# PSUM banks by stage, transposes ahead of the bank wait, and reordered loads in a pre-LayerNorm transformer layer on 8 cores

**Profiler page.** The page is one execution under the profiler, slowest core; times in us unless marked ns, Lnnn a source line. Parts: engine busy times, 40 slices in busy tenths (PEclk is TensorE's granted clock), DMA queues, the critical chain, the costliest instruction groups (busy, mean ns, idle before and its releaser), DMA issues.

```text
span 2272.7 us, 34129 instructions; the slowest of 8 cores (2229.1 to 2272.7 us)
## 1 busy us (share of the span) xinstructions
PE 2111.6 (93%) x13600; PEld 1195.0 (53%) x13600; DVE 871.6 (38%) x943; ACT 833.1 (37%) x1038; POOL 75.0 (3%) x124
## 2 busy tenths in 40 slices
PE   1779999999999999898799999999999999999998
PEld 1445757666666757454354544545545455454553
DVE  2425554545454545563223223223232222322322
ACT  3534545555555555451330321403313123031230
POOL 1100000000000000122000000000000000000000
PEclk9989999999999999999999999999999999999999
DMA  7429231130303020522520211101102011010113
GB/s 199 138 40 183 40 75 31 27 56 2 57 1 57 2 38 2 218 93 93 204 70 1 70 42 31 68 14 66 47 28 70 15 56 56 16 69 28 48 36 129
DMA packets 21024, 142.97 MB, mean 63 GB/s; under 512 B 2816, under 2 KB 2944, under 8 KB 11136
## 3 DMA queue, kind: packets, MB, share of 16 engines
q1 hardware_dynamic: 15120, 97.52, 12.2%
q0 software_dynamic: 5024, 42.99, 9.3%
q10 hardware_dynamic: 720, 0.19, 0.0%
HBM read 159.57 MB, written 23.07 MB: 80 GB/s over the span
## 4 chain that ended last, share of the span: by engine, by line
PE 89%; DVE 3%; DMA 3%; issue 3%; ACT 1%; SPq 0%; POOL 0%; DVEq 0%; ACTq 0%; POOLq 0%
PE HALF L721 33%; PE HALF L772 17%; PE PJ L644 14%; PE PJ L627 10%; PE PJ L609 4%; PE TP L567 4%; PE SC L661 2%; PE OP L675 2%; DMA XT_l<-x_full 2%; DVE KS_l L831 1%; DMA GUD_l<-u_blob 1%; DVE VS_l L842 1%; DVE YT_l L815 1%; ACT XHF_l L936 1%; PE TP L555 1%
## 5 line engine op out<-in xcount | busy, mean ns | idle before, releaser
L721 PE MATMUL HALF<-YF_l,GD_l 128*128 128x448 bf16 x2016 | 393.0, 353 | 9.0 <-ACT GD_l L1008 9.0
L721 PE MATMUL HALF<-YF_l,UD_l 128*128 128x448 bf16 x2016 | 391.7, 352 | 0.0
L772 PE MATMUL HALF<-DDG_l,HBUF_l 128*128 128x512 bf16 x1792 | 388.1, 379 | 0.0
L644 PE MATMUL PJ<-XHF_l,W_l 128*128 128x512 bf16 (+1 forms) x1536 | 364.2, 375 | 18.3 <-DVE KS_l L831 9.8
L971 ACT COPY PS_l<-TP 128x512 bf16<-128x512 bf16 (+3 forms) x400 | 217.1, 548 | 353.2 <-PE TP L567 347.2
L721 PEld LDWEIGHTS HALF<-YF_l,GD_l 128*128 128x128 bf16 x2016 | 197.5, 98 | 194.8 <-issue 11.3
L721 PEld LDWEIGHTS HALF<-YF_l,UD_l 128*128 128x128 bf16 x2016 | 197.3, 98 | 184.1
L906 DVE SCALAR_TENSOR_TENSOR HBUF_l<-HALF,USC,SIG_l 128x896 bf16<-128x896 f32 x64 | 73.7, 1151 | 559.5 <-PE HALF L721 550.3
L772 PEld LDWEIGHTS HALF<-DDG_l,HBUF_l 128*128 128x128 bf16 x1792 | 175.3, 98 | 211.0
L1015 ACT ACTIVATE SIG_l<-HALF,GSC 128x896 f32<-128x896 f32 x64 | 64.5, 1007 | 602.1 <-PE HALF L721 602.1
L627 PE MATMUL PJ<-W_l,XHF_l 128*128 128x256 bf16 x2048 | 251.3, 274 | 5.8 <-DVE KS_l L831 2.7
(11 more groups left out here) (49 smaller groups left out, 1007.7 us busy)
## 6 DMA issues: line engine op xcount, KB each, us to landing
GUD_l<-u_blob SPq DMA_DIRECT2D x64, 768.0 KB, 4.2
W_l<-f_blob POOLq DMA_DIRECT2D x24, 1024.0 KB, 9.5
XT_l<-x_full SPq DMA_DIRECT2D x16, 1024.0 KB, 7.4
wo_bf<-f_blob POOLq DMA_DIRECT2D x1, 8192.0 KB, 50.8
WO_l<-wo_bf SPq DMA_DIRECT2D x4, 2048.0 KB, 8.4
YT_l<-x_full SPq DMA_DIRECT2D x7, 1024.0 KB, 5.0
y_res<-YT_l SPq DMA_DIRECT2D x7, 1024.0 KB, 4.3
YS_l<-y_res SPq DMA_DIRECT2D x7, 1024.0 KB, 11.1
```

Of the source, the lines that this page charges most:

```text
L644: mm = e.matmul(bank[:, 0:width], w[:, c * 256 + a * 128: c * 256 + (a + 1) * 128], B.XHF[:, c * R.tk + lo: c * R.tk + lo + width], start= ...
L721: mm = e.matmul(half[:, piece * 512:piece * 512 + R.qn], weights_of[:, c * 128:(c + 1) * 128], B.YF[:, c * R.tq + piece * R.qn: c * R.tq + ...
L772: mm = e.matmul(half[:, d * 512:(d + 1) * 512], B.HBUF[:, c2 * R.tq + j * 128: c2 * R.tq + (j + 1) * 128], B.DDG[:, c2 * 2048 + d * 512: c ...
```

**Old kernel.**

| | us |
|---|---|
| median of 3 runs (lowest to highest) | 2329.13 (2279.47 to 2680.08) |
| profiled execution, its own time | 2274.23 |
| its span, core 5 (LAST), the slowest | 2272.7 |
| spans of the LAST cores 1, 3, 5, 7 | 2270.6, 2272.5, 2272.7, 2271.2 |
| spans of the FIRST cores 0, 2, 4, 6 | 2229.1, 2229.6, 2231.2, 2229.1 |
| TensorE busy, core 5 | 2111.6 (93%) |
| VectorE, ScalarE, GpSimd busy, core 5 | 871.6 (38%), 833.1 (37%), 75.0 (3%) |

**Computes.**

```python
# x: (4, 2048, 2048), 16 heads of 128
def _L0_attn_ref(x, Wqkv, bqkv, Wo, bo):
    kqv = (x @ Wqkv + bqkv).reshape(b, s, 3, 16, 128)
    q, k, v = kqv[:, :, 0], kqv[:, :, 1], kqv[:, :, 2]
    scores = einsum('bsnh,btnh->bnst', k, q) / sqrt(128)
    scores = triu(scores) - 10000.0 * tril(ones, k=-1)
    attn = softmax(scores, axis=2)
    out = einsum('bnkq,bknh->bqnh', attn, v)
    return out.reshape(b, s, 2048) @ Wo + bo

def _L0_ffn_ref(hidden_state, gate_w, gate_scale, up_w, up_scale, down_w, down_scale):
    # _dequant(w, s) = (float(w) - 128) * s[:, None], 8192 inner columns
    h = silu(hidden_state @ Wg.T) * (hidden_state @ Wu.T)
    return h @ Wd.T

x = x + _L0_attn_ref(_layernorm(x), ...)
x = x + _L0_ffn_ref(_layernorm(x), ...)
```

**Patch.** The banks are set by stage: `pj_banks` has lists for the start, the attention, the last pair and the slots behind the last scores, and `sc_banks` a number for the attention and one for the last pair. `count` works out for each unit and each item which exps and evictions it waits for. A unit calls the first of its woven transposes before it waits for its bank. On VectorE the evictions of the start's units come one input tile later. Of the first three weight sections, GpSimd issues the first at once, the second behind the LayerNorm root of input tile 2 and the third behind that of tile 5 (k is 1 and 4). On LAST the first residual tile is loaded behind `wo(0)`, into another place. In the MLP the reloads of YS are issued two at a time between the chunk loads.

```diff
         self.start, self.late = start, late
@@ -142,19 +144,11 @@
         place, pos = [], 0
         for n in range(self.ni):
             need = -(-self.ext(n) // 512)
-            if pos + need > self.sc_banks:
+            if pos + need > self.sc_banks[n >= self.ni - self.per]:
                 pos = 0
             place.append((pos, pos + need))
             pos += need
         return place
-
-    def clash(self, n):
-
-        for m in range(n - 1, -1, -1):
-            if self.place[m][0] < self.place[n][1] and \
-                    self.place[n][0] < self.place[m][1]:
-                return m
-        return None
 
     def make_slots(self):
 
@@ -187,10 +181,23 @@
...
 
     def count(self):
 
         self.unit, self.group, self.t_last = {}, {}, {}
-
-        def put(u):
+        self.bank, self.unit_free, self.sc_free = {}, {}, {}
+        user = {}
+        stage_units = [0, 0, 0, 0]
+
+        def free(banks):
+            used = [user.get(b, (0, 0)) for b in banks]
+            return max(x for x, u in used), max(u for x, u in used)
+
+        def put(u, stage):
             self.unit[u] = len(self.unit) + 1
+            choice = self.pj_banks[stage]
+            b = self.bank[u] = choice[stage_units[stage] % len(choice)]
+            stage_units[stage] += 1
+            self.unit_free[u] = free([b])
+            user[b] = (0, self.unit[u])
 
         def add(key):
             self.group[key] = len(self.group) + 1
@@ -199,10 +206,14 @@
             for g in range(4):
                 add(("x", k, g))
             for u in self.start_units(k):
-                put(u)
-        for s in self.slots:
+                put(u, 0)
+        for n, s in enumerate(self.slots):
+            if s["qk"] is not None:
+                banks = range(*self.place[n])
+                self.sc_free[n] = free(banks)
+                user.update((b, (n + 1, 0)) for b in banks)
             for u in s["units"]:
-                put(u)
+                put(u, 1 + (n >= self.ni - self.per) + (n >= self.ni))
             if s["t"] is not None:
                 for g0 in self.groups(s["t"]):
                     add(("p", s["t"], g0))
@@ -233,7 +244,8 @@
 
 
 FIRST = Plan(
-    q0=0, nq=9, nk=9, qn=384, kn=384, sc_banks=3, pj_banks=(3, 7),
+    q0=0, nq=9, nk=9, qn=384, kn=384, sc_banks=(4, 3),
+    pj_banks=((7, 3, 0, 1, 2), (7,), (7, 3), (7, 3)),
     start={2: [("k", 0, 0), ("k", 1, 0)], 3: [("q", 0, 0), ("q", 1, 0)],
            4: [("v", 0, 0)], 5: [("v", 1, 0), ("k", 0, 1), ("k", 1, 1)],
            6: [("q", 0, 1), ("q", 1, 1)], 7: [("v", 2, 0)]},
@@ -248,7 +260,8 @@
             YS=(54.25, 62.25, 70.25, 78.25, 86.25, 94.25, 102.25,
                 180.75, 188.75)))
 LAST = Plan(
-    q0=9, nq=7, nk=16, qn=448, kn=512, sc_banks=4, pj_banks=(7,),
+    q0=9, nq=7, nk=16, qn=448, kn=512, sc_banks=(4, 4),
+    pj_banks=((7, 0, 1, 2, 3), (7,), (7,), (7, 3, 2)),
     start={3: [("k", 0, 0), ("k", 1, 0)], 4: [("v", 0, 0)], 5: [("v", 1, 0)],
            7: [("k", 0, 1), ("k", 1, 1)], 8: [("v", 2, 0)], 9: [("v", 3, 0)],
            11: [("k", 0, 2), ("k", 1, 2)], 12: [("q", 0, 0), ("q", 1, 0)],
@@ -258,7 +271,7 @@
             KVQ=(142.25, 161.75), PT=181.25, PS=193.25,
             WO=(134.25, 110.25, 18.25, 34.25),
             XT=(82.25, 90.25, 98.25, 161.75), XTM=(169.75, 173.75),
-            YT=(126.25, 150.25), YTM=78.25, YF=50.25,
+            YT=(150.25, 126.25), YTM=78.25, YF=50.25,
             GUD8=(197.25, 18.25), GD=203.25, UD=2.25, SIG=24.25,
             HBUF=27.75, DDG=82.25,
             YS=(41.75, 114.25, 122.25, 130.25, 138.25, 146.25, 154.25)))
@@ -358,7 +371,8 @@
     nc.psum_base = mark
     HALF = [nc.alloc_psum_tensor(f"HALF{i}", [128, 2048], F32)
             for i in range(2)]
-    PJ = {3: SC[:, 1536:2048], 7: PJ7[:, :]}
+    PJ = {b: SC[:, 512 * b:512 * b + 512] for b in range(4)}
+    PJ[7] = PJ7[:, :]
 
     sem = nc.alloc_semaphore
     d_const, d_mask, d_scale, d_row = (sem("d_const"), sem("d_mask"),
@@ -450,11 +464,11 @@
         else:
             e.wait_ge(av, before)
             wo(0)
+            residual(0)
             e.wait_ge(pj_mm, R.last_of(sec + 1))
             wo(1)
             e.wait_ge(pj_mm, R.last_of(sec + 2))
             wo(2)
-            residual(0)
             wo(3)
             residual(1)
             e.dma_start(out=B.GUD8[0][:, :], in_=u8_src(0)).then_inc(d_u[0], 16)
@@ -469,15 +483,16 @@
         e.wait_ge(g_mm, 1)
         for t in range(2):
             e.wait_ge(d_res[t], 16 * ((R.nq + 1 - t) // 2))
-        for j in range(R.nq):
-            e.dma_start(out=B.YS[j][:, :],
-                        in_=y_res[j * 128:(j + 1) * 128, :]
-                        ).then_inc(d_ys, 16)
         for ic in range(2, ICH):
             e.wait_ge(ud_ok, ic - 1)
             e.wait_ge(dd_ok, ic - 1)
             e.dma_start(out=B.GUD8[ic % 2][:, :], in_=u8_src(ic)
                         ).then_inc(d_u[ic % 2], 16)
+            for j in range(2 * ic - 4, 2 * ic - 2):
+                if j < R.nq:
+                    e.dma_start(out=B.YS[j][:, :],
+                                in_=y_res[j * 128:(j + 1) * 128, :]
+                                ).then_inc(d_ys, 16)
 
     def gpsimd_engine(e, R):
         B = BUFS[R]
@@ -504,12 +519,13 @@
                 e.tensor_tensor(nbias, nbias, rstd, ALU.mult
                                 ).then_inc(ln_m, 1)
 
-        for s in R.w_order:
-            weights(s)
+        weights(R.w_order[0])
         e.memset(HALFC, -0.5).then_inc(half_ok, 1)
         e.wait_ge(half_ok, 1)
         for k in range(R.nk):
             root(k)
+            if k in (1, 4):
+                weights(R.w_order[1 + k // 4])
         for s in range(3, 3 * PAIRS):
             weights(s)
             if s == 5:
@@ -584,20 +600,22 @@
         def unit(u, woven):
 
             kind, p, a, b = u
-            n = R.unit[u]
-            nb = len(R.pj_banks)
-            bank = PJ[R.pj_banks[n % nb]]
-            if n > nb:
-                e.wait_ge(pj_ev, n - nb)
+            bank = PJ[R.bank[u]]
             total = 32 if kind == "v" else NCH
             stops = {i * 5 * total // (8 * len(woven)): w
                      for i, w in enumerate(woven)}
 
             def weave(i):
                 if i in stops:
-                    f, x, y = stops[i]
+                    f, x, y = stops.pop(i)
                     f(x, y)
 
+            weave(0)
+            exps, evacs = R.unit_free[u]
+            if exps:
+                e.wait_ge(ex, exps)
+            if evacs:
+                e.wait_ge(pj_ev, evacs)
             if kind == "o":
                 j, d = p, a
                 if d == 0:
@@ -653,9 +671,10 @@
             h, i = R.items[n]
             p, hh = h // 2, h % 2
             col, ext = 512 * R.place[n][0], R.ext(n)
-            if (m := R.clash(n)) is not None:
-                e.wait_ge(ex, m + 1)
-            e.wait_ge(pj_ev, max(R.q_unit(h, i), R.k_unit(h, i)))
+            exps, evacs = R.sc_free[n]
+            if exps:
+                e.wait_ge(ex, exps)
+            e.wait_ge(pj_ev, max(R.q_unit(h, i), R.k_unit(h, i), evacs))
             for s0 in range(0, ext, 512):
                 s1 = min(s0 + 512, ext)
                 mm = e.matmul(SC[:, col + s0:col + s1],
@@ -805,7 +824,7 @@
         def evac(u):
             kind, p, a, b = u
             n = R.unit[u]
-            bank = PJ[R.pj_banks[n % len(R.pj_banks)]]
+            bank = PJ[R.bank[u]]
             e.wait_ge(pj_mm, n)
             if kind == "o":
                 j, d, k = p, a, R.nk + p
@@ -848,10 +867,9 @@
                 bn = stats(k, B.XT[k % 4], q)
             bn.then_inc(ln_b, 1)
             aggregate(k)
-            if k >= 2:
-                for u in R.start_units(k - 2):
-                    evac(u)
-        for k in (R.nk - 2, R.nk - 1):
+            for u in R.start_units(k - 3):
+                evac(u)
+        for k in range(R.nk - 3, R.nk):
             for u in R.start_units(k):
                 evac(u)
```

**Estimate beforehand.** TensorE was taken to bound the kernel, with LAST ending last at 2272.7 us; LAST's terms 8 + 7 + 13 + 15 + 9 = 52 gave 2221 us, with FIRST at 2213 as the floor. Range 2203 to 2243.

**Outcome.** New time over old: 0.9843, so faster.

The changed kernel takes 2242.92 us (median of 4 runs, 2241.77 to 2244.91). Its ratio to the kernel before is 0.9843, 95% interval 0.982 to 0.9867: 1.6% faster. The median of before, 2329.13 us, holds executions in which the chip slowed one die; without them the kernel before takes 2274 to 2280 us, and the ratios and ranges from here on leave them out for every kernel.

The account below looks back on a forecast made before the run.

Parts of the forecast that it names:

- FIRST loses little on one bank: FIRST's attention: two banks' worth of work on one bank, at most one unit a slot, so little is lost.
- it ends at 2213: End of FIRST's cores: from 2229.1 us, gaining 10.7 in the MLP and about 5 at the start.
- FIRST gains 5 us at its start from fewer weight transfers: FIRST's start: a gain of about 5 us, counted towards its end at 2213 us.
- The case for 2240: FIRST's start loses 15 us as V is asked for behind tile 5; LAST's input tiles paced by ScalarE; about 2240 us.
- LAST gains 52 us: LAST's whole program: 8 + 7 start, 13 attention, 15 output projection, 9 MLP, so 2221 us.
- 8 + 7 forecast: LAST's start: 8 us from one weight section ahead of the first input tile instead of three, 7 from five projection banks.
- The transposes ahead of the bank wait give LAST 13 us: LAST's attention, 210 to 900 us: four transposes go ahead of the wait for K and V evictions, hiding most: 13 us.
- The early residual and more banks give LAST 15 us in the output projection: LAST's output projection: first residual's load and bias add hidden, 13 us; more banks behind the last scores, 2 us.
- The 2: LAST, behind the last scores: more banks give 2 us.
- The interleaved reloads give 9 us: MLP, both kinds: third weight chunk no longer queues behind all residual reloads; TensorE's GD wait goes, 9 us on LAST.

**Why the prediction was half right.**

The main cause of the outcome: the change made the LAST cores 68.7 us shorter (2272.7 to 2203.9 us on core 5), which took them off the end of the kernel, and left the FIRST cores, 8 to 14 us longer than before (2229.1 to 2231.2, then 2239.1 to 2243.4), to set the time. FIRST lost some 22 us in head pairs 0 to 6, since its projections went from two PSUM banks to one and TensorE had to wait for VectorE's evictions, and got 12 to 13 back in the MLP. With two banks given back to FIRST's attention alone (and its score banks back to three) the kernel took 2217 to 2218 us, ratio 0.974, where the change as made had 0.9843. So the time hangs on a term that the forecast put at nothing, on the kind of core that was read least.

- *2221 us, between 2203 and 2243, faster by over 2% at 0.66.* Measured 2242.92, at the very edge, and 1.6% faster. The frame was right: LAST sets the time before, has to be shortened, and FIRST is the floor. That the time still lies in the range is luck: its upper end was priced by a loss at FIRST's start that did not come, and 2221 was meant as LAST's end, which came at 2204.
- *FIRST loses little on one bank, since it has at most one unit a slot; it ends at 2213.* This is the step that failed: a cost put at nothing was some 22 us. One unit a slot (a unit is one group of projection matmuls, evicted by VectorE as a whole) does not keep neighbours apart: between the units of two slots TensorE has only the values, scores and transposes, which for the first query tiles filled 0.33 of the 0.87 us until the eviction had freed the bank. The units there then waited 0.54 and 0.65 us, and the eight longest waits of a pair add up to 3.0. Each of pairs 1 to 6 became 2.5 to 3.6 us longer (395.8 to 413.5 us together), pair 0 4.2. With the two banks back FIRST ended at 2215 to 2216, near the 2213 of the forecast. The forecast took FIRST's 10.7 us wait for gate weights from its trace and left its attention unsummed, where the waits of before show only what two banks left over.
- *FIRST gains 5 us at its start from fewer weight transfers.* It gained none: its first tile was normalized at 21.8 us before and 22.5 after, and at 22.4 with the three weight sections issued at once again; its last tile came at 78.6 and then 79.4. The case for 2240, 15 us lost because V comes late, did not come either: with the sections at once, pair 0 took 78.6 us as in the changed kernel. What pair 0 lost, 4.2 us, came with the single bank.
- *LAST gains 52 us.* It gained 68.7. Start: 8 + 7 forecast, 18.4 us up to the last input tile and 3.9 in pair 0 measured. The transfer of 36.13 us, landed at 47.08, was read as the first tile's; ScalarE normalized the first at 22.7 us, and that transfer was the fourth tile's, which was normalized at 51.9 and now is at 41.1. With the weight sections issued at once again it came at 51.7, and the last tile 10.5 us later, so the mechanism was right and the tile wrong. The Trainium skill, in DMA: Bandwidth & Descriptors, section Queues, rings and completion order, says that each DMA engine takes turns among the queue rows that it has work for; the trace agrees, in that input tiles and weight sections, which two engines issued on two queues, landed side by side before the change (at 27.3 and 27.7 us, 37.6 and 38.0, 47.0 and 47.4), while in the changed kernel the third and fourth tile landed at 28.3 and 30.9 once the one section had landed at 26.6.
- *The transposes ahead of the bank wait give LAST 13 us.* 19.1 us in pairs 1 to 6 (105.7 to 102.5 each). With the bank wait put back ahead of them LAST's pairs took 105.7 again, and FIRST's 75.2 for 68.6: the same move hid 6.6 us a pair of the very cost that the single bank made on FIRST.
- *The early residual and more banks give LAST 15 us in the output projection.* 13 us for the residual and 2 for the banks were forecast; 8.0 came in pair 7 and 10.4 behind it. The wait of 5.9 us for the first residual is gone, but the addition of the bias to that tile, now early, ran on GpSimd beside an instruction of VectorE that took 4.59 us for 0.59; where the two did not meet, pair 7 took 117.9 us for the 130.3 of before, 12.4 less. With the bank wait ahead of the transposes again pair 7 still took 121.3 us on core 5, so 9.0 of the 12.4 are not the moved transposes'. The 2 was too small: behind pair 7 TensorE waited for evictions 8 times, 8.7 us in all, on one bank, and never with the new list of three. That stayed with the bank wait put back, but those banks were not tried alone.
- *The interleaved reloads give 9 us.* 9.1 on LAST and 12.9 on FIRST. With the reloads of y_res in one block again, FIRST's cores ended at 2250.0 to 2256.0 us and LAST's at 2214.4 to 2219.8 in the profiled execution: TensorE's wait for the dequantized gate weights came back at 10.3 and 7.9 us. It was right, and it is the only term that made FIRST, which now sets the time, shorter by more than 2 us against the kernel before. The same section of the Trainium skill says that on each DMA engine a row's descriptors are consumed in ring order; the trace agrees: on core 0 the nine reloads landed in the order of their issue, the last at 746.9 us, and the chunk asked for behind them at 748.8, 24.0 us after its issue, for 4.6 in the changed kernel.

**What to carry to other kernels.**

Where different programs run side by side, sum the change for each of them, the one with slack first: it is the floor. Before a buffer is taken from a rotation, do not read the waits of the profile (they show what the rotation leaves) but add up what the engine has to do between two uses of one buffer in the shortest slot, and set it against eviction plus latency. Work that does not need the buffer belongs ahead of the wait for it; here that was worth 3.2 us a pair on one kind of core and 6.6 on the other. Work that is moved earlier meets other work there: look at what runs beside it on the engines of the chain.

**What the runs showed that was not expected.**

A change to FIRST's plan alone (its two banks back) shortened LAST too, from 2205.4 to 2201.3 us on average over its four cores and four executions each, though LAST's program was the same. The 4 us lie in pair 7: 122.3 us on all four LAST cores, then 117.9 to 118.0. There GpSimd adds the output bias to the first residual tile while VectorE scales the exponentials of a slot. On core 5 of the changed kernel VectorE started second:

```profile
880.87 4.51 POOL L545 TENSOR_TENSOR YT_l<-YT_l,BOBC 128x2048 f32<-128x2048 f32 x1 [102.70 <-DMA YT_l<-x_full]
881.18 4.59 DVE L892 TENSOR_SCALAR PT_l<-PT_l,STAT 128x1408 bf16<-128x1408 bf16 x1
```

and with FIRST's two banks back it was done before GpSimd started:

```profile
879.51 0.59 DVE L892 TENSOR_SCALAR PT_l<-PT_l,STAT 128x1408 bf16<-128x1408 bf16 x1
880.14 4.51 POOL L545 TENSOR_TENSOR YT_l<-YT_l,BOBC 128x2048 f32<-128x2048 f32 x1 [103.63 <-DMA YT_l<-x_full]
```

The same scaling took 4.59 us for 0.59 and ended 0.39 us behind GpSimd's addition (885.77 and 885.38). Over all cores of the six profiled executions 140 such scalings started while GpSimd added to a residual tile, and 98 of them took over 1 us; of the 6004 others one did. One execution shows both cases side by side, that with the bank wait ahead of the transposes: pair 7 took 125.2 and 126.9 us on cores 1 and 3, where a scaling took over 4 us, and 121.3 and 122.9 on cores 5 and 7, where none did. So here the cost of the early residual is decided by less than 1 us of timing. No run moved the addition on purpose.

And on core 0 pair 7 took 135.1 us in the changed kernel, 131.8 on core 2, 130.8 on core 4 and on all four with two banks in the attention; in it stood one wait of 2.6 us for the sum into a residual tile, whose transfer took 14.9 us on core 0 and 12.0 on core 4. Why it took longer there is open.
